# A weight-quantization step is issued later in the Vector engine's program

### Which function is being tuned?

```python
def attn(x, Wq, bq, Wk, bk, Wv, bv, Wo, bo):
    q = jnp.einsum('bsd,kd->bsk', x, Wq) + bq
    k = jnp.einsum('bsd,kd->bsk', x, Wk) + bk
    v = jnp.einsum('bsd,vd->bsv', x, Wv) + bv
    scores = jnp.einsum('bqk,bsk->bqs', q, k) / jnp.sqrt(jnp.float32(KD))
    masked = jnp.where(causal, jnp.abs(scores), -jnp.inf)
    weights = jax.nn.softmax(masked, axis=2)
    out = jnp.einsum('bqs,bsv->bqv', weights, v)
    return jnp.einsum('bqv,dv->bqd', out, Wo) + bo

def ffn(x, kernel, bias, a, b):
    scale = jnp.max(jnp.abs(kernel)) / 7.0
    w = jnp.clip(jnp.round(kernel / scale), -8.0, 7.0) * scale
    return jnp.einsum('bsd,df->bsf', x, w) + bias + (x @ a) @ b

x = x + layernorm(attn(layernorm(x), ...))
x = x + layernorm(ffn(layernorm(x), ...))
```

### What was edited?

The chunk of group g is no longer quantized at the end of group g. It is issued in group g+1, just behind that group's first two chain issues. The last chunk stays at the end of its group. The number of operations, and their sizes, are the same.

```diff
@@ -469,6 +469,8 @@
                 if g + 1 < NGROUP:
                     emit_chain(g + 1, 0)
                     emit_chain(g + 1, 1)
+                if do_quant and g > 0:
+                    quant_chunk(g - 1)
 
                 def proj_fm(wreg, biascol, scale, evac_dst_fn, first_waits, src_shape_fn=None):
                     nonlocal ac_sbbank
@@ -547,7 +549,7 @@
                         emit_T(g + 1, sub)
                         if sub < 2:
                             emit_chain(g + 1, sub + 2)
-                if do_quant:
+                if do_quant and g == NGROUP - 1:
                     quant_chunk(g)
```

### What does the profiler show before the change?

How to read it: one execution, slowest core, us unless ns; L and a number is a source line. 1 busy time by engine, 2 the same in 40 slices (tenths; PEclk the granted TensorE clock), 3 DMA queues, 4 the chain that set the end, 5 groups by cost and what they waited for, 6 DMA issues and landing times.

```text
span 4215.4 us, 56515 instructions; the slowest of 8 cores (4183.9 to 4215.4 us)
## 1 busy us (share of the span) xinstructions
PE 2756.7 (65%) x16955; PEld 1654.9 (39%) x17129; DVE 1354.6 (32%) x2038; ACT 1406.0 (33%) x3137; POOL 406.8 (10%) x725
## 2 busy tenths in 40 slices
PE   2376768455566676777833888845566667677763
PEld 1232323233344444555611333323344445555541
DVE  3425354243333333222232222033433333322223
ACT  0133344223333333333312555322333333333331
POOL 0000000000001111111100000000001111111110
PEclk9988889687788898788966999977888888898986
DMA  4522221311222223233303222221222222233320
GB/s 149 186 72 66 71 77 48 118 58 59 80 70 78 81 82 102 86 101 96 96 15 125 72 79 71 75 85 63 75 66 72 72 96 86 90 101 99 100 73 15
DMA packets 96557, 348.13 MB, mean 83 GB/s; under 512 B 16245, under 2 KB 16373, under 8 KB 94858
## 3 DMA queue, kind: packets, MB, share of 16 engines
q0 software_dynamic: 63680, 220.25, 16.9%
q1 hardware_dynamic: 32586, 124.26, 9.1%
HBM read 266.85 MB, written 77.59 MB: 82 GB/s over the span
## 4 chain that ended last, share of the span: by engine, by line
PE 50%; DVE 22%; ACT 14%; issue 8%; DMA 4%; ACTq 1%; DVEq 1%; SPq 0%; POOLq 0%; POOL 0%
PE OTp L869 10%; PE SBp L486 10%; PE SBp L828 8%; PE EB L713 6%; DVE sqb L194 6%; DVE stats L191 6%; PE EB L617 5%; PE OTp L527 4%; DVE t L453 2%; PE EB L675 2%; DVE sqb L215 2%; DVE x L655 2%; ACT stats L202 2%; ACT stats L200 2%; ACT t L625 1%
## 5 line engine op out<-in xcount | busy, mean ns | idle before, releaser
L869 PE MATMUL OTp<-PT,V_buf 128*128 128x256 bf16 x4352 | 661.1, 303 | 580.5 <-ACT PT L849 580.3
L869 PEld LDWEIGHTS OTp<-PT,V_buf 128*128 128x128 bf16 x4352 | 455.9, 107 | 708.5 <-issue 620.8
L828 PE MATMUL SBp<-Qs,Ktr 128*128 128x256 bf16 x4352 | 638.2, 298 | 45.9 <-DMA Qs<-q_scr 42.3
L486 PE MATMUL SBp<-lnT,wsl 128*128 128x512 bf16 x2000 | 489.3, 407 | 178.7 <-ACT Qs L493 140.8
L890 POOL DMA_DIRECT2D Ktr<-k_scr x544 | 301.0, 554 | 2245.7 <-PE SBp L828 2197.8
L828 PEld LDWEIGHTS SBp<-Qs,Ktr 128*128 128x128 bf16 x4352 | 429.5, 106 | 178.4 <-issue 90.6
L486 PEld LDWEIGHTS SBp<-lnT,wsl 128*128 128x128 bf16 x2048 | 209.8, 103 | 452.7 <-issue 245.9
L207 DVE TENSOR_TENSOR stats<-stats 128x1 f32<-128x1 f32 x256 | 40.9, 160 | 997.0 <-ACT stats L205 993.1
L617 PE MATMUL EB<-wsl,OT_sb 128*128 128x512 bf16 x984 | 272.3, 424 | 133.8 <-ACT t L625 119.8
L836 ACT ACTIVATE Sa<-SBp 128x256 f32<-128x256 f32 x544 | 209.0, 384 | 381.1 <-PE SBp L828 358.4
L198 ACT ACTIVATE stats<-stats 128x1 f32<-128x1 f32 x256 | 51.9, 203 | 757.8 <-DVE stats L197 751.4
(11 more groups left out here) (87 smaller groups left out, 2677.9 us busy)
## 6 DMA issues: line engine op xcount, KB each, us to landing
Ktr<-k_scr POOLq DMA_DIRECT2D x544, 256.0 KB, 3.0
xb<-x SPq DMA_DIRECT2D x128, 512.0 KB, 3.5
y<-xb POOLq DMA_DIRECT2D x64, 512.0 KB, 4.0
q_scr<-Qs POOLq DMA_DIRECT2D x32, 512.0 KB, 5.0
k_scr<-Ktr POOLq DMA_DIRECT2D x64, 256.0 KB, 2.9
Qs<-q_scr SPq DMA_DIRECT2D x32, 512.0 KB, 6.1
xb<-fk SPq DMA_DIRECT2D x8, 512.0 KB, 5.9
xb<-wo SPq DMA_DIRECT2D x8, 512.0 KB, 6.3
```

The lines of the kernel that those rows point to most:

```text
L486: E("tensor", lambda e, wreg=wreg, kc=kc, dc=dc, bk_=bk_: e.matmul(out=SBp[:, bk_ * 512:bk_ * 512 + 512], lhsT=wsl[:, wreg * 8192 + dc * 1 ...
L828: E("tensor", lambda e, j=j, dc=dc, sp=sp, qof=qof: e.matmul(out=SBp[:, sp * 512:sp * 512 + 256], lhsT=Ktr[:, (j % 4) * 1024 + dc * 128:(j ...
L869: lst=(last and vc % 2 == 1): e.matmul(out=OTp[b_][:, col:col + 256], lhsT=V_buf[:, j * 1024 + vc * 128:j * 1024 + (vc + 1) * 128], rhs=PT ...
```

### What were the times without the change?

| | |
|---|---|
| timed runs, us | 4333.49, 4543.26, 4205.54 (median 4333.49) |
| the profiled execution's own time, us | 4216.94 |
| its span, slowest core, us | 4215.4 (the cores: 4183.9 to 4215.4) |
| PE (TensorE matmul) busy | 2756.7 us (65%) |
| DVE (VectorE) busy | 1354.6 us (32%) |
| ACT (ScalarE) busy | 1406.0 us (33%) |
| PE idle ahead of the Q and K projections (line 486), whole span | 178.7 us, of it 140.8 us until ScalarE had emptied a bank (line 493) |
| quantization steps, line 453 | 104 of 1.225 us, from 252.1 to 718.5 us |
| granted TensorE clock, mean of the slowest core | 0.844 |

### What happened to the run time?

Change in run time: -2.5%.

The changed kernel took 4106.99 us (median of 10 runs, 4101.7 to 4180.01), the kernel before 4206.41 us (median of 10 runs, lowest 4198.95). The ratio is 0.9753, with a 95% interval of 0.9724 to 0.9782: faster by 2.5%, or 104 us of 4206.41. The medians of the core spans went from 4196 to 4100 us. Some executions fall into a slower state (4333.49 and 4543.26 us before, 4180.01 us after) and are left out of the ratio. The two medians, over all ten runs, differ by 99.4 us, which lies inside the ratio's interval (92 to 116 us).

A forecast was written before the change was run, and what follows sets the result against it. In the first phase A TensorE sets the pace, except VectorE at group boundaries. Saving 15.9 us at each of 6 boundaries, 95 us, from the profiled 4216.94 us gives about 4120 us; predicted 4118 us, range 4092 to 4225 us.

The forecast's parts named there:

- The sum: First phase A's group boundaries: TensorE idling falls from 18.84 to 2.92 us, gaining 15.9 us at each of 6, 95 us.
- A boundary of the second phase A: Model for the changed boundary: only the chains' own latency stays, TensorE idling 2.92 us.
- The rival: V part: ScalarE reaches chains 2 while VectorE quantizes, TensorE loses 114 us again, time near 4217 us; within 2%: 0.21.
- this slack: First phase A: chain 2 and 3 statistics ready near 502 us, ScalarE asking near 508 us, so no new wait.
- The chance: Whole kernel: faster by over 2% 0.77, within 2% 0.21, slower by over 2% 0.02; the gain 2.3%.

### Why was the prediction right?

- **The main cause: a queue behind a queue.** Before the change, 19.7 us of quantization stood in VectorE's program ahead of the next group's first layernorm chain (statistics on VectorE, then small steps on ScalarE). ScalarE's program had those small steps ahead of the Q evacuations, which empty the two PSUM banks that the Q matmuls fill. So TensorE, both banks full, idled 18.8 to 19.4 us at each of six group boundaries, 114.3 us in all. After the change, 19.8 us of this wait were left. With the quantization moved only between the two chains that stand ahead of the Q evacuations, TensorE idled 22.83 us at a boundary and the kernel took 4226.6 us, so both chains have to be ahead of it. With the quantization left in its old place and the chains behind the Q projection instead, the wait at Q was gone and the kernel took 4141 us, so ScalarE's order is a link of the cause. With the 13 comparison steps of each chunk left out at the old place, it took 4105 us, the time of the changed kernel, so the stall was the length of those steps. The Trainium skill, PSUM — Partial Sum Buffer, Engine vs sequencer instructions, says that ScalarE, VectorE and GpSimdE "queues are strict FIFO". By that rule a late chain holds whatever was issued behind it; the trace agrees, with 15.90 us of ScalarE's wait and the evacuations right behind.
- **The sum.** 18.84 - 2.92 = 15.9 us at each of 6 boundaries, 95 us, was predicted. The waits behind the Q evacuations fell by 94.5 us between the slowest cores' profiles, and the time by 104 us, the interval reaching from 92 to 116 us. The forecast of 4118 us lay 11 us above the measured 4106.99 us mainly because it started from the profiled execution of 4216.94 us, 10.5 us above the measured median of the kernel before; its own sum, 4216.94 - 95, gives 4122 us. A boundary of the second phase A, where nothing is quantized, was a good model of the boundary after.
- **What the sum left out.** A long pause also takes the clock. Before, the granted clock stood at 0.50 (1.2 GHz) in the later part of the pause, and still when TensorE was at work again; the Q and K matmuls behind the pause (109 or 110 in the records of core 6) took 25.9 to 26.1 us at each of the six boundaries. In the changed kernel, on the same core, the pause was 3.03 us and the clock stayed at 1.00 (2.4 GHz) in it; behind it the same matmuls took 24.33 us at three boundaries and 25.6 to 25.8 us at the other three. Together these are 6.1 us (247.6 us of busy time before, 241.5 us after, for 1000 Q and K matmuls), and with the 96.4 us of wait that went on this core they give 102.5 us; its phase A had shortened by 102.3 us. The clock's part differs from core to core, though: on core 1 the matmuls took 248.5 and 248.3 us, the wait fell by 91.5 us and the phase shortened by 91.7 us. Over the eight cores the wait fell by 91.5 to 96.9 us and the phase by 90.6 to 102.3 us. So the wait is the gain on every core, and the clock adds between nothing and 6 us. Some windows, before on core 6, then after on core 4 (a pause of 4.71 us) and on core 6 (a pause of 3.03 us up to 424.88 us); the third number from the end is the granted clock:

```profile
484.00:488.00 4.00, 0.00 (x0) 0.00 (x0) 3.69 (x4) 0.00 (x0) 0.54 (x1) 0.50 0.19 68
498.00:500.00 2.00, 2.00 (x6) 0.69 (x5) 0.00 (x0) 0.00 (x0) 0.00 (x0) 0.50 0.53 199
502.00:504.00 2.00, 2.00 (x11) 0.88 (x9) 0.00 (x0) 0.69 (x1) 0.00 (x0) 1.00 0.00 0
```

```profile
480.00:484.00 4.00, 0.51 (x3) 0.01 (x1) 2.09 (x6) 1.94 (x5) 0.00 (x0) 1.00 0.40 131
486.00:488.00 2.00, 2.00 (x7) 0.64 (x5) 1.90 (x2) 0.00 (x0) 0.00 (x0) 0.50 0.95 365
```

```profile
424.00:426.00 2.00, 1.12 (x6) 0.56 (x7) 1.79 (x3) 1.37 (x2) 0.00 (x0) 1.00 0.50 160
```

The Trainium skill, TensorE: Matmul & The Clock Gate, What's actually happening, says that the half clock is the default and that activity releases it. The trace before the change agrees: 0.50 in the idle stretch from 484 to 488 us, and 1.00 again from 502 us, after TensorE had worked since 497.15 us. In the changed kernel a pause of 4.71 us, too, was followed by a stretch at the half clock.
- **The rival.** The fear was that the stall would come back in the V part, because chains 2 and 3 now stand behind the quantization. It did not: chain 2's statistics were ready 12.5 us before ScalarE asked. The prediction had put this slack at about 6 us. Counted from the group's first Q matmul, the end of the quantization and that of the statistics were right to 0.1 us, and ScalarE's demand came 6.4 us later than reckoned: the Q and K matmuls with their pause took 34.2 us instead of 27.6 + 2.92 = 30.5 us, and ScalarE had 2.7 us of evacuations to do behind the first V tile. The prediction priced this rival at 4217 us; by its own terms (6 x 2.92 = 17.5 us left at Q, and 114 us in the V part) a full return would have come to about 4236 us, above the range. With the comparison steps of six chunks done twice, 18 us more of VectorE at each boundary, the rival did come true in small: ScalarE waited 5.87 us, and the time rose by 44.7 us.
- **The chance.** 2.3% was forecast, near the bound of 2%; 2.5% came, and the interval (2.2 to 2.8%) lies above the bound.

### What carries over to other kernels?

Work that nobody waits for still has a place in an in-order program, and the place that looks like the end of a step is ahead of the next step's first links. Ask of each long filler which engine stands still on the instruction behind it, and what that engine has behind that: here a 20 us filler on VectorE (32% busy over the span) starved TensorE by way of ScalarE (33% busy). Put it behind the last short link that the other engines need now, check that it ends before the next one is needed (here 12.5 us to spare), and take a stretch of the same program without the filler as the measure of what is left.

### What did the runs show of the hardware that was not expected?

- TensorE's pause costs more than its length where it takes the clock and nothing hides the slow work: with the quantization steps doubled, 4.57 us of idling in the V part were followed by 8 transposes in 1.15 us instead of 0.62 and 8 V matmuls in 3.37 us instead of 1.89; 5.87 us of lateness on ScalarE became 7.5 us of the V part on average.
- Where another engine sets the pace, the slow work is free. At the start of a group, 16 Q matmuls in 5.30 us were followed by a wait of about 3.0 us, and 16 in 3.61 us by one of 4.71 us: 8.3 us both times, since ScalarE emptied the first bank no sooner.
- The same short pause was followed by either speed: a wait of 2.19 us ahead of Q, behind a V part without pauses, by 16 matmuls in 3.61 us at one boundary of the changed kernel, and by 16 matmuls in 5.30 us at another of its boundaries and in the kernel with the quantization between the chains:

```profile
485.85 5.30 PE L489 MATMUL SBp<-lnT,wsl 128*128 128x512 bf16 x16 [2.19 <-ACT stats L198]
```

What decides between the two was not tested.
